# Splitting the experts' weights into high and low halves in four pieces instead of one pass

## What was changed

The raw buffer becomes two buffers of 128x512. Each weight matrix is loaded, rounded and subtracted in four pieces, which take the two buffers in turn. On ScalarE the pieces of the first weights go before the exponentials (two) and behind the first two of them; those of the second weights go one behind each of the first four Gelu pairs. On GpSimd two pieces of the first weights go ahead of the first product and two behind products 0 and 1; those of the second weights go behind products 2, 3 (two) and 4. In SyncE's order all four loads of the first weights come ahead of the chunk's delta, u and first b loads.

```diff
     with ExitStack() as ctx:
         sb, psum, sems = memory(nc, ctx)
         ident = sb("m_ident", [P, P])
-        raw = sb("w_raw", [P, KT * QH])
+        raw = sb("w_raw", [P, 2, QH])
         w1h, w1l = sb("w1h", [P, KT, QH], F32R), sb("w1l", [P, KT, QH], F32R)
         w2h, w2l = sb("w2h", [P, HT, D], F32R), sb("w2l", [P, HT, D], F32R)
         xTh, xTl = sb("xTh", [P, KT, CAP], F32R), sb("xTl", [P, KT, CAP], F32R)
...
         warm = sb("warm", [P, 2])
         pm = psum("pm", [P, 4, 512])
         pt = psum("pt", [P, 4, 512])
-        s_ = sems("m_", """ident raw_in w_hi w_lo x_got0 x_got1 x_got2 x_got3 x_turned x_hi x_lo l1 gelu h_free l2
+        s_ = sems("m_", """ident raw_in0 raw_in1 w_hi w_lo x_got0 x_got1 x_got2 x_got3 x_turned x_hi x_lo l1 gelu h_free l2
             acc_free exp h_turned summed bmul scan b_in0 b_in1 d_in u_in0 u_in1 s_out0 s_out1 s_out2 s_out3
             b2_in staged add_staged added0 added1 cleared biased carried act_at dve_at pool_at sp_at""")
         block = ctx.enter_context(nc.Block())
...
                     src = dr.b[ds(e, 1)].rearrange("o n t -> n (o t)")[ds(NPQ * q + m, 1)]
                     sp.dma_start(brow[:, m % 2], src.to_broadcast([P, CH])).then_inc(s_[f"b_in{m % 2}"], 16)
-                def weights(it, which):
-                    sp.wait_ge(s_["w_lo"], 2 * it + which + 1)
-                    sp.wait_ge(s_["w_hi"], 2 * it + which + 1)
-                    src = a["w1" if which == 0 else "w2"][ds(it, 1)].rearrange("o p f -> p (o f)")
-                    sp.dma_start(raw[:], src).then_inc(s_["raw_in"], 16)
+                def weights(it, which, pieces):
+                    for c in pieces:
+                        sp.wait_ge(s_["w_lo"], 4 * (2 * it + which) + c + 1)
+                        src = a["w1" if which == 0 else "w2"][ds(it, 1), :, c * QH:(c + 1) * QH].rearrange("o p f -> p (o f)")
+                        sp.dma_start(raw[:, c % 2], src).then_inc(s_[f"raw_in{c % 2}"], 16)
                 def load_u(h):
...
                     sp.dma_start(dr.s[ds((e - 1) * CH + tb * P, P)], s_acc[:, tb, :]).then_inc(s_[f"s_out{tb}"], 16)
                 def quarter(it, q, first, last):
-                    weights(it, 0)
+                    weights(it, 0, range(4))
                     if first:
                         sp.wait_ge(s_["exp"], 8 * NQ * e + 1)
...
                         sp.wait_ge(s_["biased"], TILES * e + 1)
                         sp.dma_start(b2[:], a["fc2_b"][ds(e, 1)].to_broadcast([P, D])).then_inc(s_["b2_in"], 16)
-                    weights(it, 1)
                     load_b(it, q, 1)
+                    weights(it, 1, range(2))
                     if first and not isinstance(e, int):
                         for tb in range(TPC):
                             store_s(tb)
-                    for m in range(2, NPQ):
-                        load_b(it, q, m)
+                    load_b(it, q, 2)
+                    weights(it, 1, range(2, 4))
+                    load_b(it, q, 3)
                 quarters(e, sp, quarter)
...
                         if not (first and isinstance(e, int) and s < LAG):
                             turn_h(e, q, s, first, last)
-                    pe.wait_ge(s_["w_lo"], 2 * it + 2)
+                    pe.wait_ge(s_["w_lo"], 4 * (2 * it) + 4 + 2)
                     for s in range(8):
                         g, j = s // 4, s % 4
                         if first and j == 0:
...
                         mm.then_inc(s_["l1"], 1)
                         step(s)
-                    pe.wait_ge(s_["w_lo"], 2 * it + 3)
+                    pe.wait_ge(s_["w_lo"], 4 * (2 * it + 1) + 4 + 2)
                     for t in range(TILES):
                         g, c = t // 4, (t % 4) * P
...
         @block.scalar
         def _(act):
-            act.sem_inc(s_["w_hi"], 1)
             act.sem_inc(s_["exp"], 1)
             act.wait_ge(s_["cleared"], 1)
...
                 act.wait_ge(s_["x_turned"], TILES * e + t + 5)
                 act.activation(xTh[:, :, t * P:(t + 1) * P], bank.rearrange("p (k s) -> p k s", k=KT), ACT.Copy).then_inc(s_["x_hi"], 1)
-            def split_w(it, which):
+            def split_w(it, which, c):
                 hi = w1h if which == 0 else w2h
-                act.wait_ge(s_["raw_in"], 16 * (2 * it + which) + 16)
+                act.wait_ge(s_[f"raw_in{c % 2}"], 16 * (2 * (2 * it + which) + c // 2) + 16)
                 act.wait_ge(s_["l1" if which == 0 else "l2"], 8 * it + 1)
-                act.activation(hi[:].rearrange("p k f -> p (k f)"), raw[:], ACT.Copy).then_inc(s_["w_hi"], 1)
+                act.activation(hi[:, c, :], raw[:, c % 2], ACT.Copy).then_inc(s_["w_hi"], 1)
             def going(e):
...
                     if not (first and begins):
-                        split_w(it, 0)
+                        for c in range(2):
+                            split_w(it, 0, c)
                     tokens = first and not begins
                     lag = 2 if tokens else 0
                     for i in range(LATE + lag):
...
                             act.wait_ge(s_["d_in"], 16 * e + 16)
                         if i >= lag:
                             exp(i - lag)
+                            if i - lag < 2 and not (first and begins):
+                                split_w(it, 0, 2 + i - lag)
                     act.activation(warm[:, 1:2], warm[:, 0:1], ACT.Gelu)
                     for g in range(2):
...
                             bias = keep["b1"][:, ds(4 * it + j, 1)]
                             act.activation(hh[:, g, j, :], pm[:, j, :], ACT.Gelu, bias=bias)
                             act.activation(pm[:, j, :], pm[:, j, :], ACT.Gelu, bias=bias).then_inc(s_["gelu"], 1)
-                            if g == 0 and j == 1:
-                                split_w(it, 1)
+                            if g == 0:
+                                split_w(it, 1, j)
                         if g == 0:
                             for i in range(LATE, 8):
                                 exp(i)
...
             for t in range(TILES):
                 split_x(0, t, pm[:, t % 4, :])
-                if t == 3:
-                    split_w(0, 0)
+                if t >= 4:
+                    split_w(0, 0, t - 4)
             chunk(0)
             with act.Fori(1, NCH) as e:
                 chunk(e)
...
         @block.gpsimd
         def _(pool):
-            pool.sem_inc(s_["w_lo"], 1)
+            pool.sem_inc(s_["w_lo"], 2)
             pool.sem_inc(s_["bmul"], 4)
             def stage_rows(e):
...
             def chunk(e):
                 def quarter(it, q, first, last):
-                    def low(which):
+                    def low(which, c):
                         hi, lo = ((w1h, w1l), (w2h, w2l))[which]
-                        pool.wait_ge(s_["w_hi"], 2 * it + which + 2)
-                        pool.tensor_tensor(lo[:].rearrange("p k f -> p (k f)"), raw[:], hi[:].rearrange("p k f -> p (k f)").bitcast(F32), ALU.subtract).then_inc(s_["w_lo"], 1)
-                    low(0)
+                        pool.wait_ge(s_["w_hi"], 4 * (2 * it + which) + c + 1)
+                        pool.tensor_tensor(lo[:, c, :], raw[:, c % 2], hi[:, c, :].bitcast(F32), ALU.subtract).then_inc(s_["w_lo"], 1)
+                    LOWS = {0: ((0, 2),), 1: ((0, 3),), 2: ((1, 0),), 3: ((1, 1), (1, 2)), 4: ((1, 3),)}
+                    low(0, 0)
+                    low(0, 1)
                     for i in range(8):
                         m, h = i // 2, i % 2
                         if first and i < 2:
...
                             pool.wait_ge(s_[f"b_in{m % 2}"], 16 * (2 * it + m // 2) + 16)
                         pool.wait_ge(s_["scan"], 8 * it + i + 1)
                         pool.tensor_tensor(ub[:, h], u[:, 2 * h:2 * h + 2, :], brow[:, m % 2:m % 2 + 1, :].to_broadcast([P, 2, CH]), ALU.mult).then_inc(s_["bmul"], 1)
-                        if i == 2:
-                            low(1)
+                        for which, c in LOWS.get(i, ()):
+                            low(which, c)
                         if first:
                             if i == 1:
                                 stage_adds(e)
```

## The computation

```python
a = jnp.exp(delta[..., None] * A[None, None])            # 512 channels x 16 states
b = delta[..., None] * B_in[:, :, None, :] * x_conv[..., None]
def step(h, ab):
    a_t, b_t = ab
    h = a_t * h + b_t
    return (h, h)
_, hs = jax.lax.scan(step, jnp.zeros((B, D, N), x.dtype), ...)
y = jnp.einsum('btdn,btn->btd', h_all, C_in) + x * D_param
...
h = jax.nn.gelu(jnp.einsum('ecd,edh->ech', disp, fc1_w) + fc1_b[:, None, :], approximate=False)
eo = jnp.einsum('ech,ehd->ecd', h, fc2_w) + fc2_b[:, None, :]
```

## Baseline

| what | value |
|---|---|
| median of 3 runs (range) | 2161.86 us (2161.03 to 2163.65) |
| the profiled execution: its own time, its span | 2175.82 us, 2174.0 us |
| TensorE busy | 1884.3 us (87%) |
| VectorE busy | 1909.0 us (88%) |
| ScalarE busy | 1215.3 us (56%) |
| GpSimd busy | 1383.0 us (64%) |
| granted TensorE clock, mean | 0.936 |
| first matmul of the loop ready in the trace | about 330 us |

### Profiler output for the unedited kernel

The page is one execution under the profiler, slowest core; times in us unless marked ns, Lnnn a source line. Parts: engine busy times, 40 slices in busy tenths (PEclk is TensorE's granted clock), DMA queues, the critical chain, the costliest instruction groups (busy, mean ns, idle before and its releaser), DMA issues. The chain is left out here.

```text
span 2174.0 us, 30995 instructions
## 1 busy us (share of the span) xinstructions
PE 1884.3 (87%) x9160; PEld 1477.4 (68%) x9160; DVE 1909.0 (88%) x2038; ACT 1215.3 (56%) x1778; POOL 1383.0 (64%) x606
## 2 busy tenths in 40 slices
PE   6667829999999999999999999999999999999500
PEld 3223317888778788878887888788877887788400
DVE  6777938988998889898989998999899989988599
ACT  3265737656656665656565655665656565655121
POOL 1167748657866676667567756675667566766444
PEclk9877758999999999999999999999999999999855
DMA  9623344214421451235124412441244124321597
GB/s 290 238 44 77 118 187 97 83 58 140 96 80 63 136 117 63 68 128 116 63 68 133 116 58 68 147 102 58 73 142 102 58 79 152 89 75 62 133 320 248
DMA packets 89192, 246.96 MB, mean 114 GB/s; under 512 B 13296, under 2 KB 14320, under 8 KB 77808
## 3 DMA queue, kind: packets, MB, share of 16 engines
q1 hardware_dynamic: 70640, 207.30, 28.2%
q0 software_dynamic: 18176, 37.83, 9.6%
q10 hardware_dynamic: 256, 0.26, 0.1%
HBM read 173.66 MB, written 71.70 MB: 113 GB/s over the span
## 5 line engine op out<-in xcount | busy, mean ns | idle before, releaser
L988 POOL TENSOR_TENSOR ub_sb<-u_sb,brow_sb 128x1024 f32<-128x1024 f32 x256 | 639.7, 2499 | 410.2 <-DVE a_sb L1078 406.3
L1078 DVE TENSOR_TENSOR_SCAN a_sb<-a_sb,state,ub_sb 128x512 f32<-128x512 f32 x512 | 884.5, 1767 | 11.6 <-issue 7.7
L738 PE MATMUL pm<-xTh,w1l 128*128 128x512 f32 x1024 | 424.2, 414 | 11.8 <-DVE xTl L1026 5.3
L738 PE MATMUL pm<-w2h,hl 128*128 128x512 f32 x1024 | 423.9, 414 | 0.0
L740 PE MATMUL pm<-xTh,w1h 128*128 128x512 f32 x1024 | 402.8, 393 | 0.0
L740 PE MATMUL pm<-w2h,hh 128*128 128x512 f32 x1024 | 402.5, 393 | 0.0
L739 PE MATMUL pm<-w2l,hh 128*128 128x512 f32 x1024 | 399.5, 390 | 0.0
L739 PE MATMUL pm<-xTl,w1h 128*128 128x512 f32 x1024 | 399.3, 390 | 0.0
L1049 DVE SCALAR_TENSOR_TENSOR s_acc<-pt,ct_keep,s_acc 128x512 f32<-128x512 f32 x480 | 352.1, 734 | 27.1 <-PE pt L768 26.2
L888 ACT ACTIVATE a_sb<-delta_sb,neg_a_keep 128x512 f32<-128x512 f32 x512 | 330.1, 713 | 6.5
L768 PE MATMUL pt<-m_ident,a_sb 128*128 128x128 f32 x2048 | 308.2, 273 | 25.5 <-DVE a_sb L1078 17.8
(11 more groups left out here) (130 smaller groups left out, 2139.9 us busy)
## 6 DMA issues: line engine op xcount, KB each, us to landing
w_raw<-in_w SPq DMA_DIRECT2D x64, 1024.0 KB, 5.0
brow_sb<-b_chunks SPq DMA_DIRECT2D x128, 256.0 KB, 3.5
moe_rows<-zeros_sb SPq DMA_DIRECT2D x5, 2048.0 KB, 16.8
xin_sb<-in_x SPq DMA_DIRECT2D x8, 1024.0 KB, 6.3
xn_rows<-xn_sb SPq DMA_DIRECT2D x8, 1024.0 KB, 8.5
delta_chunks<-ln_sb SPq DMA_DIRECT2D x8, 1024.0 KB
u_chunks<-u_now_sb SPq DMA_DIRECT2D x16, 512.0 KB, 4.7
delta_sb<-delta_chunks SPq DMA_DIRECT2D x8, 1024.0 KB, 7.8
```

The costliest lines, as they stand in the source:

```text
L738: pe.matmul(out, sl, mh, start=start, stop=False)
L988: pool.tensor_tensor(ub[:, h], u[:, 2 * h:2 * h + 2, :], brow[:, m % 2:m % 2 + 1, :].to_broadcast([P, 2, CH]), ALU.mult).then_inc(s_["bmul ...
L1078: op = dve.tensor_tensor_scan(abuf[:, m, 2 * h + k, :], abuf[:, m, 2 * h + k, :], ub[:, h, k, :], state[:, ds(col, 1)], ALU.mult, ALU.add)
```

## Timing with the edit

Change in run time: +17.9%.

| | before | after |
|---|---|---|
| median of 4 runs (range) | 2161.66 us (2161.03 to 2163.65) | 2548.86 us (2545.20 to 2549.91) |
| ratio | 1 | 1.1786 (95% interval 1.1766 to 1.1807) |
| profiled execution: its own time, its span | 2175.82 us, 2174.0 us | 2545.20 us, 2543.4 us |

The change costs 387 us, 17.9%. The forecast was 2241 us. The page after, its first lines: the span, then busy time and share of each engine.

A forecast was written before the change was run, and what follows sets the result against it. The prediction took TensorE as the loop's limit, 1646 of 1682 us busy. It summed 2162 + 64 (+2 us a quarter) + 15 (once at the start) = 2241 us, range 2185 to 2300.

The forecast's parts named there:

- a wait at the quarter's start: At the quarter's start TensorE waits some 0.8 us for the first weights' last low pass, now behind the second multiplication.
- TensorE bounds the loop: In the loop TensorE is the limit, 1646 of 1682 us busy, about 1.1 us idle in each of 32 quarters.
- Piece 3 of the second weights comes late to ScalarE: Second layer: the exponentials behind its split delay a bank to about 19.5 us; TensorE needs it at 19.1 us and waits.
- the 3.1 us of a quarter: TensorE's waits in each quarter of the loop, 3.1 us against 1.1 before: +2 us a quarter, +64 us.
- The delta load queued behind pieces 2 and 3: At the start delta lands 7.8 us after them, then two multiplications and two low passes: about 15 us later, once.
- Shorter passes may win back idle time at most: Four shorter GpSimd passes spread collisions with VectorE's scans, winning at most 36 us; rival 2140 us, chance of faster 0.07.

## Afterwards

### Why the prediction was wrong: a wait at the quarter's start nearly eight times too small

The main cause of the measured 387 us is the two small raw buffers: a piece of the weights can be loaded only after GpSimd's low pass two pieces earlier, and other loads and engines stand behind that load. With four buffers of the same size, together as large as the single buffer before, and nothing else changed, the kernel took 2261.7 us against 2548.9: 74% of the loss came back. With two buffers, and instead GpSimd's low passes ahead of its first product and SyncE's loads of b, u and delta ahead of pieces 2 and 3, it took 2326.6 us: 57% came back, and 7.25% over the kernel before was left. The two shares overlap, as the orders cost most where two buffers hold a load up. With four buffers and all low passes of the first weights ahead of the first product the kernel took 2203.0 us, and with the second weights' loads ahead of the stores as well 2154.5 us, 0.57% faster than before (0.37 to 0.78%).

Point by point:

- **TensorE bounds the loop, with 36 us idle in it, and a change can only add to that idle time or win it back.** Right for the idle time, which was 286 us more over the span after the change. But its busy time, taken as fixed, grew as well, by 83 us.
- **Piece 3 of the second weights comes late to ScalarE, which stands there in order ahead of the late exponentials.** Right, and near in size: ScalarE stood 4.66 us for it in a quarter of the trace, and TensorE's waits for the hidden values and for late scans came to 42.2 + 15.3 us in 32 quarters, 1.8 us each; the forecast was the 3.1 us of a quarter less 0.8 at its start, 2.3 us.
- **At the quarter's start TensorE waits some 0.8 us for the last low pass of the first weights, which follows the second of GpSimd's products.** This step failed: the term was stated without a sum, and it was nearly eight times too small. TensorE waited 169.9 us in 28 starts, 6.1 us each and 7.9 at most. In its place the runs showed a queue. The quarter's first b row is loaded behind pieces 2 and 3 of the first weights, and piece 3 waits for a low pass. The first product stood for that row in 23 quarters, 109.6 us in all, and the low pass of piece 2, the second product and the last low pass follow it one after the other. VectorE's last scan pair, which the second product also follows, had by then been done for 1.0 us or more in all 24 starts of a chunk's second to fourth quarter. The forecast counted this queue for delta alone, and only once. With the loads of b, u and delta moved ahead of pieces 2 and 3 alone, the waits at the start fell to 79.0 us, 3.2 us each, and the kernel took 2394.4 us. What is left depends on how far VectorE is ahead, which the forecast did not size. Before the change the last pair ended 1.45 us ahead of TensorE's last matmul at the starts of each chunk's third and fourth quarters, so that a product of 2.4 us and a pass of 1.3 us behind it already leave an estimated 2.3 us, not 0.8. With the loads moved it ended 0.3 us ahead at these starts; VectorE still stood 261 us in all for hidden values that ScalarE delivered late, and ScalarE 170 us for pieces of the second weights. With four buffers alone the pair ended 2.5 us ahead there, and the waits fell to 44.7 us, 1.9 us each.
- **The clock.** The sum left it out. After the pause of 6.47 us the granted clock was 0.50, 1.2 GHz, and matmuls took 0.63 us, not 0.39. A step that takes 3.19 us at 2.4 GHz took about 5.1 us (1238.35 to 1243.49, from start to start). Of the loop's 6144 matmuls of 128x512, 372 took over 0.55 us after the change and 25 before; they start 0.43 us apart instead of 0.23, which makes an estimated 69 of the 83 us of extra busy time. The mean granted clock fell from 0.936 to 0.891. The Trainium skill, "TensorE: Matmul & The Clock Gate", section "Part 1: The HAM clock gate", names 1.2 GHz for an idle array and 2.4 GHz for a busy one, and the trace agrees with its 0.50 and 1.00.
- **The delta load queued behind pieces 2 and 3 costs about 15 us once, at the start.** The start was near: the first matmul came 12.3 us later, counted from the first weight load (34.1 against 21.8 us), or 17.3 us later, counted from the last transpose of the tokens (18.67 against 1.41 us). But the same queue stands at each chunk's end, and the sum left that out: ScalarE stood 16 us for delta there, with a token split behind it, and TensorE 78.1 us in 7 ends, 11.2 us each. With the loads of b, u and delta moved ahead of pieces 2 and 3 alone it was 24.4 us.
- **Shorter passes may win back idle time at most.** The sum gave this nothing, and as the change stood nothing of it could show. VectorE's scans did get shorter, from 1767 ns on average to 1551 in the changed kernel, where the engines often stand, and to 1715 in the kernel with four buffers, the low passes ahead and the second weights' loads ahead of the stores. That kernel was 0.57% faster than before; that the shorter scans are the reason is not shown. The Trainium skill, "SBUF — State Buffer", section "Who interferes with whom", says that a VectorE instruction with two inputs in SBUF contends with a GpSimd instruction that reads SBUF. The trace agrees: a scan pair alone took 2.45 us, and 4.45 us beside two low passes, which took 3.45 us there, where one alone took 1.29 us.

What stays open: moving the loads of b, u and delta took 91 us off the 169.9 us at the quarter's start, but how that divides between the wait for the b row and the collisions behind it, as scan pairs, products and low passes then ran beside one another, was not measured apart. And of the 48 us that the last edit (loads ahead of the stores) gave, some 26 were accounted for by its waits and an estimated 14 by the clock.

### What to carry to other kernels

When a buffer is made smaller, follow the load that refills it: what releases it, which queue issues it, and what else stands behind it in that queue and on the engine that reads it, each time around the loop and not only at its start. Here the refill of a piece waited for the low pass two pieces earlier, and one late load delayed three engines whose shares of busy time had been 56 to 88%. With a buffer for every piece, and each piece's load issued well ahead of its use, the kernel in pieces was 0.57% faster than the one in single passes. Where two engines follow each other around a loop, a delay in one half has to be carried into the next half's sum, as a later wait may be the place where it is paid.

### What the runs showed that was not expected

A load of 256 KB took 3.2 us from issue to landing where one of 1024 KB had taken 5.0 us, so four small ones behind one another, an estimated 12.8 us without the passes between them, cannot replace one large one. And a pause of 6.5 us of TensorE costs more than itself: the granted clock was 0.50 when it started again, and the first step afterwards took some 2 us longer.
